# Splitting the softmax shift into bf16 parts before it is turned to columns instead of after

### Which function is being tuned?

```python
# B=8 sequences, S=112 rows, D=256; 16 heads of 16
x = x + attn(layernorm(x))          # sparse self-attention: the change is here
x = x + xattn(layernorm(x), ctx)    # one head, 375 context rows
x = x + ffn(layernorm(x))           # ternary weights, exact gelu

def attn(x):
    q, k, v = split(x @ w_qkv + b_qkv)                # (b, 16, 112, 16)
    scores = einsum('bhid,bhjd->bhij', q, k) * 16**-0.5
    scores = where((j % 32 == 0) | (abs(i - j) <= 64), scores, -inf)
    return softmax(scores) @ v  @ w_out + b_out
```

### What was edited?

VectorE rounds the 16 columns of negated maxima to bf16 and writes the remainder beside them, as 32 columns of a bf16 tile with the rows still on the partitions. TensorE turns both with one bf16 product against the bf16 identity into 32 partitions of PSUM. ScalarE copies these 32 rows into ms_s in one operation. VectorE no longer subtracts behind that copy. The selection and the mask rows are laid out to match: the parts lie in rows 0 to 15 and 16 to 31, the mask rows from 32 on. The new VectorE step stands right behind the fourth row maximum, ahead of the low part of the heads; the old one stood last in the slot. nmax has one buffer instead of two.

```diff
-        nmax = sb("nmax", [S, 2, NH])
+        nmax = sb("nmax", [S, NH])
+        nmx_s = sb("nmx_s", [S, LOW], BF16)
...
-            return banks[OP if b else SMALL][0:NH, 0:S]
+            return banks[OP if b else SMALL][0:LOW, 0:S]
...
                 act.wait_ge(mt_ok, b + 1)
                 after(act, st_p, NG * (b - 1))
                 act.wait_ge(ld_s, 64)
-                act.copy(ms_s[0:NH, b % 2, :], shift_bank(b)).then_inc(hi_ok, 1)
+                act.copy(ms_s[0:LOW, b % 2, :], shift_bank(b)).then_inc(ms_ok, 1)
...
-            def shift_low(b):
-
+            def shift_parts(b):
+
+                after(dve, mt_ok, b)
+                dve.wait_ge(max_ok, NG * (b + 1))
+                dve.tensor_copy(nmx_s[:, 0:NH], nmax[:]).then_inc(hi_ok, 1)
                 dve.wait_ge(hi_ok, b + 1)
-                after(dve, st_p, NG * (b - 1))
-                dve.tensor_tensor(ms_s[LOW:LOW + NH, b % 2, :], shift_bank(b), ms_s[0:NH, b % 2, :],
-                                  ALU.subtract).then_inc(ms_ok, 1)
+                dve.tensor_tensor(nmx_s[:, NH:LOW], nmax[:], nmx_s[:, 0:NH], ALU.subtract).then_inc(nmx_ok, 1)
...
                 if g == 0:
-                    after(dve, mt_ok, b - 1)
-                dve.tensor_reduce(nmax[:, b % 2, GH * g:GH * g + GH],
+                    after(dve, nmx_ok, b)
+                dve.tensor_reduce(nmax[:, GH * g:GH * g + GH],
...
                 row_max(b, 2)
                 row_max(b, 3)
+                shift_parts(b)
...
                     heads_low(b - 2)
                 if b == B - 1:
                     norm_rows(0)
-                shift_low(b)
...
             def shift_to_columns(b):
-                pe.wait_ge(max_ok, NG * (b + 1))
+                pe.wait_ge(nmx_ok, b + 1)
                 after(pe, o_ok, b - 1)
-                pe.transpose(shift_bank(b), nmax[:, b % 2, :], eye_s[0:S, 0:S]).then_inc(mt_ok, 1)
+                pe.matmul(shift_bank(b), nmx_s[:], eyeb_s[0:S, 0:S], start=True, stop=True).then_inc(mt_ok, 1)
...
-    mask_rows = np.r_[NH:LOW, LOW + NH:P][:len(masked)]
+    mask_rows = np.arange(LOW, P)[:len(masked)]
...
-        select[[head, LOW + head], head, :] = 1
+        select[[head, NH + head], head, :] = 1
```

More of the change, by code:

```diff
@@ L216, in build @@
             "wa_p wa_ok ws_ok wsp_ok thr_sum thr_mean thr_ok low_ok tern_ok")
-        s_ok, max_ok, mt_ok, hi_ok, ms_ok = sems("s_ok max_ok mt_ok hi_ok ms_ok")
+        s_ok, max_ok, hi_ok, nmx_ok, mt_ok, ms_ok = sems("s_ok max_ok hi_ok nmx_ok mt_ok ms_ok")
         woh_ok, wol_ok, otl_ok, ytl_ok = sems("woh_ok wol_ok otl_ok ytl_ok")
```

### What does the profiler show before the change?

One profiled execution on the slowest core, in us unless ns is written; L12 is line 12 of the kernel. 1 busy time (PEld: TensorE's weight loads), 2 busy tenths in 40 slices (PEclk: granted clock), 3 DMA queues, 4 the chain that ended last, 5 costly groups with the idle time before them and its releaser, 6 DMA issues.

```text
span 156.2 us, 3856 instructions
## 1 busy us (share of the span) xinstructions
PE 148.0 (95%) x1441; PEld 125.5 (80%) x1441; DVE 106.3 (68%) x273; ACT 74.5 (48%) x167; POOL 74.8 (48%) x110
## 2 busy tenths in 40 slices
PE   6988989998999999999999999999999998899993
PEld 2445977997889889889878986988889976899792
DVE  0599989996569668678745773767587478648821
ACT  0414574653564564563636424443347875149300
POOL 3343180689610799997999957215510125000000
PEclk9999999999999999999999999999999999999999
DMA  4999916667998499733333100210011100021022
GB/s 127 295 354 362 399 43 179 178 178 190 224 231 205 132 260 224 252 145 130 134 126 132 66 0 0 61 33 19 11 29 34 29 2 28 8 67 34 0 67 67
DMA packets 11882, 19.73 MB, mean 126 GB/s; under 512 B 1972, under 2 KB 8820, under 8 KB 11608
## 3 DMA queue, kind: packets, MB, share of 16 engines
q1 hardware_dynamic: 11128, 18.53, 39.4%
q10 hardware_dynamic: 704, 0.90, 2.0%
q0 software_dynamic: 32, 0.07, 0.2%
HBM read 12.15 MB, written 0.92 MB: 84 GB/s over the span
## 4 chain that ended last, share of the span: by engine, by line
PE 62%; DVE 21%; issue 6%; POOL 3%; ACT 3%; DMA 3%; ACTq 0%; DVEq 0%
PE bank L1014 9%; PE bank L1087 8%; PE bank L998 8%; PE bank L1293 7%; PE bank L1234 6%; PE bank L1125 5%; PE bank L1114 4%; DVE hl_s L879 4%; PE bank L1277 4%; PE bank L1103 3%; DMA x_s<-x 3%; DVE rest_s L698 2%; PE bank L1133 2%; DVE xn_s L691 2%; DVE stats L645 2%
## 5 line engine op out<-in xcount | busy, mean ns | idle before, releaser
L514 ACT ACTIVATE pt_s<-bank 112x448 f32<-112x448 f32 x32 | 16.5, 543 | 15.8 <-PE bank L1114 15.8
L785 DVE TENSOR_REDUCE nmax<-bank 112x4 f32<-112x448 f32 x32 | 18.5, 615 | 1.5 <-PE bank L1103 1.5
L357 POOL TENSOR_SCALAR low_s<-w_s,thr 128x512 f32<-128x512 f32 x8 | 12.7, 1586 | 8.2 <-DMA k_st<-part_s 8.2
L645 DVE BATCH_NORM_STATS2 stats<-x_s 112x6 f32<-112x256 f32 x24 | 9.6, 422 | 6.1 <-DMA x_s<-x 5.6
L438 POOL TENSOR_TENSOR x_s<-x_s,b_s 112x256 f32<-112x256 f32 x8 | 6.0, 748 | 16.2 <-DVE x_s L859 16.2
L395 POOL TENSOR_TENSOR part_s<-rest_s,part_s 128x448 bf16<-128x448 f32 x8 | 8.5, 1064 | 9.4 <-ACT part_s L461 9.3
L1087 PE MATMUL bank<-k_st,q_st 96*112 96x112 bf16 x128 | 11.9, 215 | 0.7 <-issue 0.5
L358 POOL TENSOR_SCALAR w_s<-w_s,thr 128x512 f32<-128x512 f32 x8 | 12.6, 1570 | 0.0
L879 DVE TENSOR_TENSOR hl_s<-h_s,hh_s 128x448 fp32r<-128x448 f32 x14 | 9.1, 661 | 5.0 <-ACT hh_s L596 4.9
L1234 PE MATMUL bank<-p2t_s,ctx_r 125*128 125x112 f32 x96 | 12.0, 275 | 0.0
L1087 PE MATMUL bank<-q_st,k_st 96*112 96x112 bf16 x128 | 11.9, 215 | 0.0
(11 more groups left out here) (125 smaller groups left out, 370.5 us busy)
## 6 DMA issues: line engine op xcount, KB each, us to landing
ctx_t<-ctx_cols SPq DMA_DIRECT2D x4, 750.0 KB, 18.0
ctx_r<-ctx_rows SPq DMA_DIRECT2D x4, 750.0 KB
w_s<-w_t SPq DMA_DIRECT2D x2, 1024.0 KB, 10.6
q_st<-part_s SPq DMA_DIRECT2D x12, 112.0 KB, 2.3
k_st<-part_s SPq DMA_DIRECT2D x12, 112.0 KB, 2.3
q_st<-part_s SPq DMA_DIRECT2D x6, 224.0 KB, 4.0
k_st<-part_s SPq DMA_DIRECT2D x6, 224.0 KB, 5.7
x_s<-x SPq DMA_DIRECT2D x2, 448.0 KB, 5.9
```

The source lines that it names most:

```text
L357: pool.tensor_scalar(low_s[:, c % 2, :], wf[:, sl], thr[:, 2, i:i + 1], None, ALU.is_lt).then_inc(low_ok, 1)
L514: act.activation(pt_s[:, g, :, :], banks[2 + g % 2][0:S, 0:GH * S].rearrange("p (h s) -> p h s", h=GH), ACT.Exp, scale=DH ** -0.5).then_in ...
L645: dve.bn_stats(stats[:, n, b, :], (x_s if n == 0 else x1_s)[:, b, :]).then_inc(st_ok, 1)
L785: dve.tensor_reduce(nmax[:, b % 2, GH * g:GH * g + GH], banks[score_bank(b, g)][0:S, 0:GH * S].rearrange("p (h s) -> p h s", h=GH), AX.X, ...
```

### How fast was the old version?

| | |
|---|---|
| time, median of 3 runs | 157.79 us (157.75 to 158.21) |
| profiled execution, its own time | 157.95 us |
| its span, first to last instruction | 156.2 us |
| busy TensorE / VectorE / ScalarE / GpSimd | 95% / 68% / 48% / 48% |
| granted TensorE clock, mean | 1.000 |
| the eight slots | about 32 to 76 us of the span |

### What happened to the run time?

New time over old: 1.026, so slower.

The kernel became slower: 162.0 us (161.26 to 162.95, 4 runs) against 157.92 us, a ratio of 1.026 with a 95% interval from 1.024 to 1.028, or 4.1 us. The range of the prediction ended at 158.6 us.

The account below looks back on a forecast made before the run. TensorE was taken to bound the self-attention stage; about 0.06 us of wait against 0.05 us gained a slot, over seven slots 0.2 us less to 0.4 us more, near 0.1 us, gave 157.9 us, range 157.2 to 158.6.

Parts of the forecast that it names:

- TensorE bounds the stage: Self-attention stage: TensorE is the bound, busy 6.00 of every 6.00 us, with one batch slot taking about 5.9 us.
- the two new operations lie on the path: Between last row maximum and turning: two small VectorE operations the turning must wait for, with 0.31 to 0.40 us of room.
- the old subtraction behind the turning was off the path: VectorE behind ScalarE's copy: removing the 0.27 us subtraction gains nothing, as its first reader comes a good microsecond later.
- the narrow product would give something back: TensorE's turning: a bf16 product of about 0.21 us replaces 0.27 us of fp32, saving some 0.05 us a slot.
- the estimate of 0.42 us for the two operations: Row maximum to turning: two VectorE operations of 0.155 to 0.162 us, about 0.03 us before each, 0.05 us to TensorE.
- a wait of 0.02 to 0.11 us a slot: TensorE ahead of the turning: waits for the two VectorE operations, on average about 0.06 us a slot.
- A slower kernel: The two operations take 0.25 us each, TensorE loses about 0.2 us in seven slots: 159.1 us; slower by over 0.3%: 0.20.

### Why was the prediction wrong?

The main cause: the two new VectorE operations, a copy from SBUF to SBUF and a subtraction with two SBUF inputs, were held up by GpSimd's large operations on SBUF, and TensorE, the bound of this stage, waited for them. With the same two steps done as reductions, and nothing else in VectorE's and TensorE's order changed, the kernel took 158.42 us instead of 162.0 us, against 158.15 us for the kernel before. That gives back 3.6 of the 4.1 us.

- That TensorE bounds the stage was right. It was busy all of every slot before, and the wait put ahead of it came out in the time: TensorE waited ahead of seven of the eight turnings, 4.1 us in all.
- That the two new operations lie on the path was right: with both added but waited for by nobody the kernel took 158.89 us. That the old subtraction behind the turning was off the path is borne out by the kernel with the reductions, which lacks it too and gained nothing by that.
- That the narrow product would give something back was right, but 0.05 us a slot was too small: the next product started 0.01 us after it instead of 0.19 us, and TensorE's busy time fell from 5.90 to 5.80 us a slot.
- The step that failed is the estimate of 0.42 us for the two operations, from which the prediction had a wait of 0.02 to 0.11 us a slot. It took their length from small VectorE operations of 0.155 to 0.162 us, and took it as constant. Beside GpSimd the copy took up to 1.37 us and the subtraction up to 0.66 us, and TensorE waited up to 1.34 us. Undisturbed, they do last 0.17 us each, but even then the pair takes 0.55 us from the end of the row maximum to the turning (71.97 + 1.14 = 73.11 to 73.66, the seventh turning), 0.13 us more than estimated. That this longer pair and the larger gain of the narrow product nearly cancel (with GpSimd's rounding moved out of the stage a slot took 5.88 us against 5.90 us) is luck: both terms were too small.
- A slower kernel was considered, but with another mechanism and too small: 0.25 us for each operation whatever GpSimd does, and 159.1 us.
- One more term appeared that no step had: in the profiled execution TensorE, after an idle 1.17 us, ran at the 1.2 GHz level for about three microseconds (43.0 to 46.0 us), and one slot took 6.70 us. The other three executions of the kernel were at full clock and still took 161.26 to 162.32 us, so this explains part of the spread and not the loss.

The trace before already showed both halves of the cause. GpSimd's line of its page, 3.9 us a digit, has 9 (90% or more) in five of the seven slices from 51 us to the end of the stage. And one group of small VectorE operations, with both inputs in SBUF, has a mean of 218 ns, since one of its nine took 0.66 us instead of 0.16 us: it started at 9.60 us, while a GpSimd subtraction ran since 9.52 us.

```profile
POOL 3343180689610799997999957215510125000000
...
L674 DVE SCALAR_TENSOR_TENSOR root<-tmp,root 112x4 f32<-112x4 f32 x9 | 2.0, 218 | 0.3
```

The Trainium skill, "SBUF — State Buffer", section "Who interferes with whom", says that VectorE and GpSimd share one pair of SBUF ports, exclusively: VectorE's copies in a two-port mode, and its operations with two SBUF inputs against a GpSimd operation that reads SBUF, contend for it, and a reduction never does. The traces agree as far as they go: the copy took up to 1.37 us, the two-input subtraction up to 0.66 us (1.17 us in the kernel where nobody waits for it), and the reductions 0.19 to 0.20 us in every slot. That the copy ran in the two-port mode no trace shows.

### What carries over to other kernels?

The length of a small VectorE operation is not one number. If it is a copy from SBUF to SBUF or has two SBUF inputs, look in the timeline at what GpSimd does at that moment: a copy of 16 columns can last until the GpSimd operation beside it ends, here 1.37 us instead of 0.17 us. One SBUF input alone does not make it safe, as the copy has only one. The old form of this kernel was not held: its subtraction, which read one operand from PSUM, took 0.26 to 0.27 us at all eight turnings. This one started in the middle of the same GpSimd subtraction of 1.28 us (from 40.25 us) beside which the copy was later held:

```profile
40.74 0.26 DVE L778 TENSOR_TENSOR ms_s<-bank,ms_s 16x112 bf16<-16x112 f32 x1 [1.00 <-ACT ms_s L503]
```

When such a step must lie on the path of the bounding engine, give it a form that was not held here (a reduction, or a two-input operation with one operand in PSUM), or keep GpSimd's large operations away from it. That the PSUM operand is what spared the old subtraction was not tested by itself.

### What did the runs show of the hardware?

How long VectorE is held depends on the GpSimd operation. Beside one with two inputs it was held to the end in three cases: in the kernel after the change the copies ended at 41.42, 60.79 and 79.36 us, and GpSimd's subtractions at 41.39, 60.75 and 79.32 us. Beside one with one input (1.57 us long) VectorE got in earlier. These are the sixth and the eighth turning of the kernel after the change:

```profile
66.73 1.56 POOL L359 TENSOR_SCALAR w_s<-w_s,thr 128x512 f32<-128x512 f32 x1
66.95 0.49 DVE L779 CAST nmx_s<-nmax 112x16 bf16<-112x16 f32 x1
67.47 0.18 DVE L781 TENSOR_TENSOR nmx_s<-nmax,nmx_s 112x16 bf16<-112x16 f32 x1
...
79.10 0.26 DVE L779 CAST nmx_s<-nmax 112x16 bf16<-112x16 f32 x1
79.30 1.57 POOL L358 TENSOR_SCALAR low_s<-w_s,thr 128x512 f32<-128x512 f32 x1
79.39 0.62 DVE L781 TENSOR_TENSOR nmx_s<-nmax,nmx_s 112x16 bf16<-112x16 f32 x1
```

The copy ends at 67.44 and the subtraction at 80.01, each 0.71 us after GpSimd's operation began and long before it ended; so it was at 54.09 and 61.44 us as well. A copy that arrived 1.04 us after the start of such an operation, in the kernel where nobody waits (57.20), was held until 57.76, where the operation was over. It looks as if GpSimd gave way once in the middle and then at the end; that reading was not tested. The Trainium skill, "SBUF — State Buffer", section "Who interferes with whom", has the pair of ports held for the whole instruction; the two-input cases agree, and the 0.71 us of the one-input cases does not, so here the measurement decides.

TensorE's gain from the narrow product was larger than the difference of the two durations (265 and 223 ns) suggested: the next product started 0.01 us after it instead of 0.19 us. But the turning itself stood later: with GpSimd's large operations moved away it started 0.66 us after the value products ahead of it (46.41 to 47.07), 0.06 us behind the end of VectorE's subtraction, where the old one started after 0.50 us (44.80 to 45.30). So 0.02 us a slot was left, which is the 5.88 us against 5.90 us.
